# Expert rows scattered in token order by GpSimd, with the second bias added in the expert stage

### What does this kernel compute?

```python
logits = x @ Wg + bg
vals, idx = jax.lax.top_k(logits, 2)
gates = jax.nn.softmax(vals, axis=-1)
...
h1 = jax.nn.gelu(jnp.einsum('ecd,edh->ech', h, w1) + b1[:, None, :], approximate=False)
h2 = jnp.einsum('ech,ehd->ecd', h1, w2) + b2[:, None, :]
...
core = jnp.zeros((N, D), x.dtype).at[tok_s].add(g_s[:, None] * y_s)
y = x + core
mean = jnp.mean(y, axis=0)
var = jnp.mean((y - mean) ** 2, axis=0)
out = (y - mean) * jax.lax.rsqrt(var + 1e-5) * gamma + beta
```

### Which lines change?

GpSimd now scatters each expert tile with an indirect DMA to the rows of its own nodes. `expert_rows` becomes two arrays of 4096 rows, one for the first and one for the second choice of each node, zeroed during the graph convolution (before: during the table stage). The token list holds the row to write; its low 12 bits are the row to gather. The second bias enters the expert stage as a matmul of three bfloat16 parts of b2, accumulated with the second product. The output stage loads the two arrays plainly, 5 tiles at a time, and has neither bias product nor gather. Four groups of buffers of the expert stage now lie in the memory of `acc`, and the sums over masks that ran between the first expert groups are gone.

```diff
...
@@ -1321,6 +1312,9 @@
         pd = ctx.enter_context(nc.psum_tensor("p_dense", [P, 2, 512], F32))
         pc = ctx.enter_context(nc.psum_tensor("p_comb", [P, 512], F32))
         iop = ctx.enter_context(nc.psum_tensor("iota_in_psum", [P, 1024], BF16))
+        zero = sb("zero_row", [P, F])
+        zeros = sem("zeros_ready")
+        y_zeroed = sem("y_zeroed")
         consts = sem("conv_consts")
         hot_ready = sem("hot_ready_c")
         built = sem("built")
@@ -1345,8 +1339,18 @@
         def cut(a, at, n):
             return a[:, at:at + n] if isinstance(at, int) else a[:, bass.ds(at, n)]
 
+        @block.sync
+        def _(sp):
+            sp.wait_ge(zeros, 1)
+            for j in range(8):
+                sp.dma_start(D.y[j * IDS // 4:(j + 1) * IDS // 4, :].rearrange("(p m) f -> p m f", p=P),
+                             zero[:, :].rearrange("p (o f) -> p o f", o=1).to_broadcast([P, IDS // 4 // P, F])
+                             ).then_inc(y_zeroed, 16)
+            sp.wait_ge(y_zeroed, 16 * 8)
+
         @block.gpsimd
         def _(g):
+            g.memset(zero[:, :], 0.0).then_inc(zeros, 1)
             g.iota(iob[:, :], [[0, P]], base=0, channel_multiplier=1,
                    allow_small_or_imprecise_dtypes=True).then_inc(consts, 1)
             g.iota(iof[:, :], [[1, 2 * P]], base=0, channel_multiplier=0,
...
@@ -1578,6 +1582,9 @@
         ooff = sb("ooff", [P, 1])
         e1 = sb("e1", [P, NT])
         bt = sb("b1_rows", [NE, HID])
+        b2f = sb("b2_rows", [NE, F])
+        b2p = sb("b2_parts", [NE, 3, F], BF16)
+        b2w = sb("b2_by_part", [3, NE, F], BF16)
         px = ctx.enter_context(nc.psum_tensor("pxg", [P, 2, 512], F32))
         pm = ctx.enter_context(nc.psum_tensor("pmg", [P, 2, 512], F32))
         pw = ctx.enter_context(nc.psum_tensor("pwg", [P, 2, 512], F32))
@@ -1609,14 +1616,15 @@
         b1t_ready = sem("b1t_ready")
         w1 = [sb(f"w1_{u}", [P, 2, HID]) for u in range(XG)]
         w2 = [sb(f"w2_{u}", [P, 4, F]) for u in range(XG)]
-        xb = [sb(f"xb{u}", [P, F]) for u in range(XG)]
-        ext = [sb(f"xbt{u}", [P, 2, P]) for u in range(XG)]
-        h1 = [sb(f"h1_{u}", [P, 4, P]) for u in range(XG)]
-        yb = [sb(f"yb{u}", [P, F]) for u in range(XG)]
+        room = C.acc[:, :, :].rearrange("p a b -> p (a b)")
+        xb = [room[:, u * F:(u + 1) * F] for u in range(XG)]
+        yb = [room[:, (XG + u) * F:(XG + u + 1) * F] for u in range(XG)]
+        ext = [room[:, (2 * XG + u) * F:(2 * XG + u + 1) * F].rearrange("p (c n) -> p c n", c=2) for u in range(XG)]
+        h1 = [room[:, 3 * XG * F + u * HID:3 * XG * F + (u + 1) * HID].rearrange("p (j n) -> p j n", j=4)
+              for u in range(XG)]
         gi = [sb(f"list{u}", [P, 1], I32) for u in range(XG)]
-        gtmp = sb("gm_tmp", [P, NT, NE])
-        near = sb("slot_near", [P, 2, NT])
-        far = sb("slot_far", [P, 2, NT])
+        si = [sb(f"rows{u}", [P, 1], I32) for u in range(XG)]
+        tokx = sb("token_of_slot", [P, NTOK], I32)
         w_loaded = [sem(f"w_loaded{u}") for u in range(XG)]
         x_loaded = C.slots[XG:2 * XG]
         y_stored = [sem(f"y_stored{u}") for u in range(XG)]
...
@@ -1665,6 +1674,10 @@
                                  .rearrange("o (c p) f -> (o p) c f", p=P)).then_inc(w_loaded[u], 16)
 
             body(0, 0)
+            sp.wait_ge(b2_ch, 5)
+            sp.dma_start(D.b2p, b2p[:, :, :].rearrange("e j f -> e (j f)")).then_inc(b2_out, 16)
+            sp.wait_ge(b2_out, 16)
+            sp.dma_start(b2w[:, :, :], D.b2p.rearrange("e (j f) -> j e f", j=3)).then_inc(b2_in, 16)
             for b in range(NBT):
                 sp.wait_ge(z_read, TC * b + TC)
                 sp.dma_start(D.x2.rearrange("(t p) f -> p t f", p=P)[:, TC * b:TC * b + TC, :],
@@ -1679,44 +1692,72 @@
         def _(g):
             g.memset(tri[:, :], 1.0).then_inc(consts, 1)
             g.memset(onesb[:, :], 1.0).then_inc(consts, 1)
-            g.memset(C.tok[:, NE * CAP // P:NTOK], 0)
-            g.iota(tid[:, :], [[P, NT]], base=0, channel_multiplier=1,
+            g.iota(C.tok[:, NE * CAP // P:NTOK], [[0, NTOK - NE * CAP // P]], base=2 * IDS,
+                   channel_multiplier=N // P)
+            g.iota(tid[:, :, :], [[IDS, 2], [P, NT]], base=0, channel_multiplier=1,
                    allow_small_or_imprecise_dtypes=True).then_inc(consts, 1)
             g.wait_ge(consts, 3)
 
             g.affine_select(out=tri[:, :], in_=tri[:, :], compare_op=ALU.is_gt, fill=0.0, base=0,
                             pattern=[[1, P]], channel_multiplier=-1).then_inc(consts, 1)
+            g.wait_ge(b_loaded, 32)
+            for j in range(3):
+                g.tensor_copy(b2p[:, j, :], b2f[:, :]).then_inc(b2_ch, 1)
+                g.wait_ge(b2_ch, 2 * j + 1)
+                if j < 2:
+                    g.tensor_tensor(b2f[:, :], b2f[:, :], b2p[:, j, :], ALU.subtract).then_inc(b2_ch, 1)
+                    g.wait_ge(b2_ch, 2 * j + 2)
             for b in range(NBT):
                 g.wait_ge(slots_ready, b + 1)
                 for t in range(TC * b, TC * b + TC):
                     for k in range(2):
                         g.indirect_dma_start(D.list, bass.IndirectOffsetOnAxis(ap=adri[:, k, t:t + 1], axis=0),
-                                             tid[:, t:t + 1], None, bounds_check=NE * CAP - 1, oob_is_err=False
+                                             tid[:, k, t:t + 1], None, bounds_check=NE * CAP - 1, oob_is_err=False
                                              ).then_inc(listed, 16)
-            g.wait_ge(list_loaded, 16)
+            g.wait_ge(tokx_ready, 1)
             g.wait_ge(x2_stored, 16 * NBT)
             g.sem_inc(x_turned, XG)
 
-            def body(i, base):
+            def scatter(u, y):
+                g.wait_ge(y_copied, y)
+                g.nop(nofuse=True)
+                g.indirect_dma_start(D.y, bass.IndirectOffsetOnAxis(ap=si[u][:, 0:1], axis=0), yb[u][:, :], None,
+                                     bounds_check=2 * IDS - 1, oob_is_err=False).then_inc(y_stored[u], 16)
+
+            def body(i, base, first=False):
                 for u in range(XG):
-                    t = XG * (i + base) + u
                     if base:
                         at = g.value_load(C.expert[0:1, 1, bass.ds(XG * i + u, 1)], min_val=0,
                                           max_val=NTOK - 1)
                     else:
                         at = (XG * i + u) * (CAP // P)
+                    if not first:
+                        g.wait_ge(x_loaded[u].sem, x_loaded[u].base + 16 * (i + base))
+                    g.tensor_copy(gi[u][:, :], tokx[:, bass.ds(at, 1)]).then_inc(gi_ready, 1)
+                for u in range(XG):
+                    t = XG * (i + base) + u
+                    if u == 3 and not first:
+                        scatter(0, t - u - XG + 3)
                     g.wait_ge(x_turned, t + 1)
-                    g.tensor_copy(gi[u][:, :], C.tok[:, bass.ds(at, 1)]).then_inc(gi_ready, 1)
                     g.wait_ge(gi_ready, t + 1)
                     g.nop(nofuse=True)
                     g.indirect_dma_start(xb[u][:, :], None, D.x2,
                                          bass.IndirectOffsetOnAxis(ap=gi[u][:, 0:1], axis=0)
                                          ).then_inc(x_loaded[u].sem, 16)
-
-            body(0, 0)
+                if not first:
+                    for u in range(1, XG):
+                        scatter(u, XG * (i + base) + u - XG + 3)
+
+            body(0, 0, True)
             with g.Fori(0, NS - 1) as i:
                 body(i + 1, 0)
             further(g, body)
+            before = g.value_load(C.used[0:1, 2:3], min_val=NE - 1, max_val=NE - 1 + NXO)
+            for u in range(XG):
+                scatter(u, before + u)
+            stores = g.value_load(C.used[0:1, 1:2], min_val=16 * NS, max_val=16 * (NS + NO))
+            for u in range(XG):
+                g.wait_ge(y_stored[u], stores)
 
         @block.scalar
         def _(act):
@@ -1759,29 +1800,13 @@
                                                     bias=C.b1t[:, bass.ds(e, 1), j])
                     last.then_inc(g_ready, 1)
 
-                def store(u):
-                    t = XG * (i + base) + u
-                    act.wait_ge(y_copied, t + 3)
-                    act.dma_start(yrows[bass.ds(t, 1), :, :].rearrange("o p f -> (o p) f"), yb[u][:, :]
-                                  ).then_inc(y_stored[u], 16)
-
-                gelu(0)
-                gelu(1)
-                store(0)
-                gelu(2)
-                store(1)
-                gelu(3)
-                store(2)
-                store(3)
+                for u in range(XG):
+                    gelu(u)
 
             body(0, 0)
             with act.Fori(0, NS - 1) as i:
                 body(i + 1, 0)
             further(act, body)
-            stores = act.value_load(C.used[0:1, 1:2], min_val=16 * NS, max_val=16 * (NS + NO))
```

(147 more changed lines are left out.)

9 lines of the change are left out of this document (removed).

### Where does the old version spend its time?

How to read it: one execution, slowest core, us unless ns; L and a number is a source line. 1 busy time by engine, 2 the same in 40 slices (tenths; PEclk the granted TensorE clock), 3 DMA queues, 4 the chain that set the end, 5 groups by cost and what they waited for, 6 DMA issues and landing times. The chain is left out here.

```text
span 2946.4 us, 55727 instructions
## 1 busy us (share of the span) xinstructions
PE 2354.3 (80%) x16134; PEld 1776.4 (60%) x16135; DVE 1887.8 (64%) x4082; ACT 1249.3 (42%) x3147; POOL 1725.8 (59%) x1936
## 2 busy tenths in 40 slices
PE   2899767887887887887887872599999949999882
PEld 1455456676676676666666662366565529988632
DVE  6777566666666666666666665899998443221247
ACT  0233334444453443444444441888888213222202
POOL 1000277777777777777777756599997263323260
PEclk9899878888898888888888886699999979999855
DMA  6243333333333333333333321000000219999631
GB/s 211 108 159 155 140 94 101 100 102 102 101 101 101 103 99 100 103 100 101 102 100 103 101 70 51 1 0 0 0 0 0 88 37 309 336 331 327 221 91 52
DMA packets 166706, 331.60 MB, mean 113 GB/s; under 512 B 27961, under 2 KB 110150, under 8 KB 162566
## 3 DMA queue, kind: packets, MB, share of 16 engines
q0 software_dynamic: 61488, 165.33, 20.5%
q1 hardware_dynamic: 84582, 146.34, 14.5%
q10 hardware_dynamic: 20592, 19.41, 1.9%
HBM read 268.42 MB, written 62.56 MB: 112 GB/s over the span
## 5 line engine op out<-in xcount | busy, mean ns | idle before, releaser
L681 POOL DMA_INDIRECT gat<-feature_table,gidx x1056 | 1073.9, 1017 | 627.6 <-ACT gidx L719 307.4
L1000 PE MATMUL pacc<-gat,hot 128*128 128x261 f32 x2112 | 591.1, 438 | 2.6 <-DVE gat L844 1.8
L1000 PEld LDWEIGHTS pacc<-gat,hot 128*128 128x128 f32 x2112 | 452.3, 222 | 86.9 <-DVE gat L844 2.1
L1501 PE MATMUL p_dense<-h_parts,adj 128*128 128x512 f16 x1320 | 343.7, 381 | 0.0
L968 PE MATMUL per<-er,hott 128*128 x2112 | 277.0, 277 | 26.0 <-ACT hott L702 26.0
L968 PEld LDWEIGHTS per<-er,hott 128*128 128x128 f32 x2112 | 267.9, 197 | 37.6 <-issue 33.6
L714 ACT ACTIVATE gat<-gat,ex 128x64 f32<-128x64 f32 x1056 | 264.4, 334 | 0.0
L844 DVE TENSOR_TENSOR gat<-gat,ex 128x768 f32<-128x768 f32 x264 | 250.8, 964 | 1.9 <-ACT ex L742 0.3
L854 DVE TENSOR_TENSOR acc<-acc,pacc 128x261 f32 x264 | 111.7, 423 | 201.6 <-PE pacc L1000 157.7
L1383 DVE TENSOR_TENSOR hot_low<-low_wide,iota_in_psum 128x1024 bf16<-128x1024 bf16 x352 | 237.4, 674 | 1.5 <-PE iota_in_psum L1529 0.4
L1358 POOL COPY key_wide<-step_key 128x480 bf16 (+1 forms) x352 | 198.0, 582 | 39.8 <-PE p_adj L1491 39.8
(11 more groups left out here) (404 smaller groups left out, 4092.4 us busy)
## 6 DMA issues: line engine op xcount, KB each, us to landing
w<-in_L_gnn_w SPq DMA_DIRECT2D x176, 512.0 KB, 5.6
feature_table<-trow SPq DMA_DIRECT2D x30, 1040.0 KB
gat<-feature_table,gidx POOLq DMA_INDIRECT x1056, 2.8
expert_rows<-yb ACTq DMA_DIRECT2D x88, 128.0 KB, 5.2
expert_rows<-zero_row ACTq DMA_DIRECT2D x15, 512.0 KB
token_rows<-x SPq DMA_DIRECT2D x6, 640.0 KB, 3.4
x_sb<-in_x SPq DMA_DIRECT2D x1, 3712.0 KB
out<-x_sb SPq DMA_DIRECT2D x5, 640.0 KB
```

The costliest lines, as they stand in the source:

```text
L681: g.indirect_dma_start(gat[u][:, b, 0:FW], None, D.tab.rearrange("n (r f) -> (n r) f", f=FW), bass.IndirectOffsetOnAxis(ap=gidx[u][:, b:b ...
L1000: last = t_.matmul(pacc[:, n % 2, 0:GW], hot[u][:, G * n + j, :], gat[u][:, G * n + j, 0:GW], start=(j == 0), stop=(j == G - 1))
L1501: last = t_.matmul(pd[:, u, :], adj[u][:, hi, :], C.hp[:, hi, :, :].rearrange("p k f -> p (k f)"), start=(hi == 0), stop=(hi == NHI - 1))
```

### What were the times without the change?

| | value |
|---|---|
| time, median of 3 runs | 2952.67 us |
| the profiled execution's own time | 2948.13 us |
| its span in the trace | 2946.4 us |
| TensorE busy, share of the span | 2354.3 us, 80% |
| VectorE, ScalarE, GpSimd busy | 1887.8, 1249.3, 1725.8 us |
| token list scattered, first gather issued | 2351 to 2431 us, no expert product yet |
| experts | about 2430 to 2778 us |
| output stage | 2785 us to the end |
| granted TensorE clock, 2500 to 2720 us | 1.00 |
| granted TensorE clock, 2786 to 2878 us | 0.50 |

### What was predicted before the run?

It took TensorE to bound the expert stage and a per-tile round trip the output stage. Output gain -52, bias matmul +13 and small terms +4 summed to -35 us: 2918 us, range 2901 to 2941 us.

### Faster or slower?

New time over old: 0.989, so faster.

The changed kernel takes 2919.27 us (median of four runs, 2916.06 to 2921.87), the kernel before 2951.24 us beside it: a ratio of 0.989, 95% interval 0.9873 to 0.9907. The profiled execution after has a span of 2914.3 us, where before it was 2946.4 us: 32.1 us less.

| stretch | before, us | after, us | difference |
|---|---|---|---|
| start to the first transpose of an expert tile | 2425.1 | 2417.8 | -7.3 |
| that to the last copy of an expert result | 352.3 | 385.6 | +33.3 |
| that to the first weighted add | 12.9 | 16.9 | +4.0 |
| that to the mean of the batch norm | 88.6 | 27.1 | -61.5 |
| that to the end | 67.4 | 66.9 | -0.5 |

The account below looks back on a forecast made before the run.

Parts of the forecast that it names:

- What bounds the two stages: Expert stage: TensorE, busy 77.41 of 80 us; output stage: per-tile round trip of transpose, copy, bias product and column sum.
- The gain there: Output stage, first weighted add to mean: 36 us (adds 30, last column sums 6) for 88.6, about 52 us less.
- The plain loads: Output stage: 7.9 MB take 24 us at 333 GB/s and should hide under the adds.
- The bias matmul: Expert stage, on TensorE: one more bf16 matmul of 256 columns per tile, 0.15 us each, 13 us for 88 tiles.
- The strongest way to the other side: Expert stage: GpSimd's eight indirect transfers stretch groups to 18.5 us, losing 57 us, time about 2975 us; slower given 0.05.
- The small terms: Extra list mask, four index copies before first gather, extra tiles' register loads, larger first y load: may add 4 us.
- moving the zeroing and the stores: Zeroing of the row arrays and stores of expert results: moving them is free, as neither lies on the path.
- no other stage changes: Stages besides expert and output: the sum of -52, +13 and +4 us holds no separate term for them.

### Why the prediction came out near, and where a step failed

The prediction was -35 us, 2918 us; measured were 2919.27 us, and -32.1 us between the two profiles. That the total came so near is luck: the expert stage lost 20 us more than forecast, the output stage gained 9 us more, and 7 us came from stages that the forecast left as they were.

**What bounds the two stages: right, but not all of it.** The prediction took TensorE as the bound of the expert stage, and for the output stage a round trip for each of 30 tiles: transpose, copy, bias product and column sum. This round trip, 3.08 us a tile, did set the pace there. The main cause of the measured gain is that this loop and the 60 gathers beside it are gone: 27.1 us from the first weighted add to the batch norm's mean in place of 88.6 us, 61.5 us less. With only the bias product and its round trip taken out of the kernel before, the stretch took 75.6 us and the kernel 2934.7 us, since 60 gathers of 0.95 us with gaps of 0.3 us on GpSimd then set the pace. So taking out the round trip alone was not enough; a kernel without the gathers but with the round trip was not run. The prediction gave the whole stretch to the round trip and did not see the second bound; as the change removes both, this cost it nothing.

**The gain there: mechanism right, size too small (-52 us predicted, -61.5 measured).** The sum took 0.50 us for an add. By itself one still lasts 0.48 us, but in a row without waits they start 0.41 us apart, and 60 took 24.6 us. It took 1.22 us for a tile's column sum, measured at a granted clock of 0.50; after the change the last five tiles were summed at 1.00 and took 2.44 us. The plain loads hid under the adds, as forecast.

**The bias matmul: the term that failed (+13 us predicted, +36 measured).** The second bias became one more bfloat16 matmul for each of the 88 expert tiles. It was priced at 0.15 us a tile, under the bound of 0.23 us that a float32 pass of the same 256 columns takes. With the matmul taken out the kernel takes 2882.6 us, 36.7 us less (33 us by the ratios to the kernel before beside each, 0.9777 and 0.989), the expert stage 350.4 us in place of 385.6 us, and groups of four tiles are 15.71 us apart in place of 17.33: 0.405 us a tile, 36 us for 88. Only 0.11 us of the 0.405 is columns. The other 0.30 us comes from the matmul's three rows: in the trace its weight load, and that of the next product, start only together with their matmuls instead of under the matmul ahead. With the same matmul over 128 rows, 125 of them zero, both loads overlap again, groups are 16.14 us apart and the kernel takes 2890.04 us. So the bound was read from rows that all share one shape; it did not hold for a matmul that breaks the shape of the stream. The Trainium skill, "TensorEngine Tiling (Array Packing)", section Key Properties, says: "Changing tiling mode (not just tile) drains the TensorE". The loads' starts agree with that, if a matmul of three rows counts as another mode than one of 128; no run here changed the mode by other means.

A sign of this stood in the trace of the kernel before. Its graph convolution, too, has a bias matmul of three rows between products of 128 (line, engine, operation, shapes; busy us, mean ns; idle before, releaser):

```profile
L1985 PEld LDWEIGHTS pwg<-w_gcres_gate,xgt 128*128 128x128 f32 x46 | 8.0, 190 | 2.1
L1987 PEld LDWEIGHTS pwg<-bias_parts_b,ones_b 3*128 3x128 bf16 x12 | 1.1, 91 | 5.3 <-issue 5.3
```

The unit that loads weights stood idle 0.44 us before each load of three rows, and 0.05 us before a load of 128 rows. What that cost there was not tested.

**The strongest way to the other side: did not come.** It held that eight indirect transfers a group on GpSimd would stretch a group to 18.5 us. Without the bias matmul, and with all eight, groups take 15.71 us, where the kernel before took 15.77 us at the same place in the stage; copying the four indices ahead of the gathers cut the gap before one from 0.76 to 0.30 us.

**The small terms (+4 us): right in sum, not shown one by one.** They were an extra list mask, four index copies before the first gather, register loads for the extra tiles, and a larger first load of the output stage. From the last copy of an expert result to the first weighted add it is 4.0 us more, mostly the larger load, 5.79 us in place of 2.90 us. The register loads are small: a group of extra tiles grew by 1.66 us, one in the middle of the stage by 1.56 us.

**That moving the zeroing and the stores costs nothing: right. That no other stage changes, which the sum took for granted: not quite.** From the last gather of the attention stage to the first expert transpose, the stretch that now holds the zeroing, it is 682.6 us in place of 682.2 us. But the expert stage begins 7.3 us earlier in this pair of profiles. Nearly all of it lies in the attention stage, which takes 1387.5 us from its first gather to its last in place of 1394.7; a gather's median is 946 in place of 957 ns. All six profiles of the changed kernel and its variants show 946 ns and begin the expert stage 2.5 to 10 us earlier than the two of the kernel before and its variant. Using a DMA queue of ScalarE again, as the kernel before did, left the median at 946 ns. The cause is open, and part of the 7.3 us is spread between executions: the profiled one is the fastest of four.

### What carries over to other kernels?

Before a small matmul is put into a stream of full ones on a busy TensorE, look at its rows and not only its columns: here one of three rows cost 0.405 us among products of 128 rows, and padded with zeros to 128 rows 0.11 us; the kernel took 2890.04 in place of 2919.27 us, 26 us less by the ratios to the kernel before beside each. When a round trip is taken off the path, price the next bound behind it from the same rows: here it was 60 gathers at 1.25 us. Work moved to an engine that is idle there (GpSimd in the expert stage) did not lengthen the stage. And price a run of instructions by the spacing of such a run, not by the duration of one that waits on both sides.

### What was not expected of the hardware?

A matmul of 3 rows kept the weight loads on both sides from overlapping: with 32 columns and a product that is thrown away it still cost 0.31 us a tile, and as two float32 passes 0.53 us. The weight load itself is hardly longer for 128 rows than for 3, a median of 100 ns against 90 ns. The Trainium skill, "TensorE: Matmul & The Clock Gate", section LDWEIGHTS, says that the columns and not the rows set its time; these two medians agree to within 10 ns.

The granted clock in the stretch of weighted adds was 0.50 (1.2 GHz) in the kernel before, where TensorE was busy 77.80 of 89 us in short pieces around waits. In the kernel after it was 0.50 at the end of 21 us of idle time, and 1.00 (2.4 GHz) after the sums of the first ten tiles had run in one row for 6.4 us; it stayed at 1.00 through the later sums, five tiles at a time with 1.66 us of idle time between. What the clock follows there was not tried.
